# Projections in two 64-row halves and two sweeps inside the step, in an attention and gated-cell layer

### What does this kernel compute?

```python
# x: (4, 1024, 256); 16 heads of 16; all float32. b below is one of the 4 batches.
mod = (silu(c) @ wmod).reshape(4, 6, 1, -1)          # sa, ca, ga, sb, cb, gb
h = layernorm(x) * (1 + ca) + sa
Q, K, V = heads(h @ Wq.T + bq), heads(h @ Wk.T + bk), heads(h @ Wv.T + bv)
probs = softmax(Q @ K.T / 4)                         # per batch and head, 1024 x 1024
out = (probs * col_scale) @ V                        # col_scale: 0.5 for key 0, else 1
x = x + ga * (out @ Wo.T + bo)
h = layernorm(x) * (1 + cb) + sb
for xt in h:                                         # a scan over the 4 batches, state c (1024, 256)
    ft = sigmoid(xt @ wf.T + c @ uf.T + bf)
    it = sigmoid(xt @ wi.T + c @ ui.T + bi)
    gt = tanh(xt @ wc.T + c @ uc.T + bc)
    c = ft * c + it * gt
x = x + gb * tanh(h @ wo.T + c @ uo.T + bo)
```

### Which lines change?

The projections of the steps (`qk`, `v`, `wo`, `gate`, `pre`) are no longer contractions over 128 rows. Each product is cut in two by rows (64 and 64) and in two by output columns (256 and 256), and the two column halves go to two banks, `scoresT_pair`. In the first sweep column half t takes row half t, for all products; in the second sweep it takes the other row half, after the first sweep's semaphore. So the number of matmuls and of weight loads of a feature projection goes from 6 to 24, of a token projection from 12 to 24, each with 256 columns moving. A projection now takes two banks of the ring of four, and the score tiles stand around its sweeps. In every step the eight score tiles come before the values, and a transposing fill comes after the values. ScalarE copies the output from `acc` at the end of the step's exponentials, and evacuates a projection before the fourth exponential; VectorE evacuates it before the fourth maximum. The prologue and the tail keep the old projections.

```diff
@@ turn_of_banks
-            ring += [4 * i + n for n in range(4)]
-            if i in at and at[i] not in self.late:
-                ring.append(at[i])
+            ring += [4 * i, 4 * i + 1]
+            tiles = [4 * i + 2, 4 * i + 3]
+            if self.shares_ring(i):
+                pair = [at[i], at[i]]
+                ring += pair + tiles if self.by_halves(*at[i]) else tiles + pair
+            else:
+                ring += tiles
@@ tensor
+            def project_by_halves(dst, moving, swap):
+                for n, (weights, features) in enumerate(moving):
+                    for t in range(2):
+                        g = slice(TILE * (t ^ swap), TILE * (t ^ swap) + TILE)
+                        one = mm(dst[:, t, :], weights(t)[g], features(t)[g], start=(swap, n) == (0, 0),
+                                 stop=(swap, n) == (1, len(moving) - 1))
+                return one
+
+            def feature_products(et, operands):
+                rows_of = slice(et * P, (et + 1) * P)
+                for hi, lo, u in operands:
+                    for dt in range(DT):
+                        for w, f in ((w_hi, hi), (w_hi, lo), (w_lo, hi)):
+                            yield (lambda t, w=w, u=u, dt=dt: w[:, u, dt, rows_of],
+                                   lambda t, f=f, dt=dt: f[:, dt, t * D:(t + 1) * D])
+
+            def token_products(u, k):
+                for dt in range(DT):
+                    for f, w in ((f_hi, w_hi), (f_hi, w_lo), (f_lo, w_hi)):
+                        yield (lambda t, f=f, dt=dt: f[:, dt, (2 * k + t) * P:(2 * k + t + 1) * P],
+                               lambda t, w=w, dt=dt: w[:, u, dt, :])
+
+            def project(ph, name, k, swap):
...
+                if swap == 1:
+                    pe.wait_ge(first_sweep, sweeps[ph.b, name, k])
+                project_by_halves(dst, list(products), swap).then_inc(full if swap else first_sweep, 1)
@@ tensor, steps
                 for i in range(STEPS):
-                    for n in range(4 if ph.in_a_row(i) else 2):
+                    has_values = prior or i >= LAG
+                    halves = ph.shares_ring(i) and ph.by_halves(*ph.at[i])
+                    for n in (0, 1):
                         exponents(ph, i, n)
+                    if halves:
+                        project(ph, *ph.at[i], swap=0)
                     if maxima_run(ph, i):
                         for n in (0, 1):
                             max_scores(ph, i, n)
-                    if prior or i >= LAG:
-                        weigh_values(ph, i)
-                    if not ph.in_a_row(i):
+                    if halves:
+                        exponents(ph, i, 2)
+                        max_scores(ph, i, 2)
+                        project(ph, *ph.at[i], swap=1)
+                        exponents(ph, i, 3)
+                        max_scores(ph, i, 3)
+                    else:
                         for n in (2, 3):
                             exponents(ph, i, n)
-                    if maxima_run(ph, i):
-                        for n in (2, 3):
-                            max_scores(ph, i, n)
-                    if i in ph.at:
+                        if maxima_run(ph, i):
+                            for n in (2, 3):
+                                max_scores(ph, i, n)
+                    if has_values:
+                        weigh_values(ph, i)
+                    if i in ph.at and not halves:
                         fill(ph, *ph.at[i])
@@ scalar, steps
-                    first_tiles = 4 if ph.in_a_row(i) else 2
-                    exponentials(ph, i, range(first_tiles))
+                    halves = ph.shares_ring(i) and ph.by_halves(*ph.at[i])
+                    ahead = 3 if halves else 4
+                    exponentials(ph, i, range(ahead))
+                    if halves:
+                        evacuate(ph, *ph.at[i])
+                    exponentials(ph, i, range(ahead, 4))
                     if i % KT == LAG - 1 and (prior or i >= KT):
                         evacuate_output(ph, i // KT)
-                    exponentials(ph, i, range(first_tiles, 4))
-                    if i in ph.at:
+                    if i in ph.at and not halves:
                         evacuate(ph, *ph.at[i])
@@ vector, steps
+                    ahead = 3 if ph.shares_ring(i) and ph.by_halves(*ph.at[i]) else 4
                     if maxima_run(ph, i):
-                        for n in range(4):
+                        for n in range(ahead):
                             maximum(ph, i, n)
                     if i in ph.at:
                         evacuate(ph, *ph.at[i])
+                    if maxima_run(ph, i):
+                        for n in range(ahead, 4):
+                            maximum(ph, i, n)
```

More of the change, by code:

```diff
@@ L92 @@
 FEATURES = ("oT", "hT", "h2T")
+PROJECTIONS = ("qk", "v", "wo", "gate", "pre")
 BY_ACT = ("maxT", "oT", "hT", "h2T", "qk", "gate", "mod_rows")
@@ L114, in __init__ @@
         self.places = [self.place(n) for n in range(len(self.plan))] if self.by_turns else []
-        late = [(name, k) for i, name, k in self.plan if i is not None and not maxima_run(self, i)]
-        self.late = late
+        self.late = [(name, k) for i, name, k in self.plan if i is not None and not maxima_run(self, i)]
+        self.at = {step: (name, k) for step, name, k in self.plan}
         self.ring = self.turn_of_banks()
         self.features = [(name, k) for _, name, k in self.plan if name in FEATURES]
-        self.at = {step: (name, k) for step, name, k in self.plan}
     def of_steps(self):
@@ L153, in turn_of_banks, with shares_ring, by_halves, second_turn @@
             return []
-        at = {i: (name, k) for i, name, k in self.plan}
+        at = self.at
         ring = []
         for i in range(STEPS):
-            ring += [4 * i + n for n in range(4)]
-            if i in at and at[i] not in self.late:
-                ring.append(at[i])
+            ring += [4 * i, 4 * i + 1]
[5 more added lines that the diff above has]
+                ring += tiles
         assert all(isinstance(user, int) for user in ring[-TURNS:])
         return ring
-    def in_a_row(self, i):
-        return i - 1 not in self.at or self.at[i - 1] in self.late
+    def shares_ring(self, i):
+        return i in self.at and self.at[i] not in self.late
+    def by_halves(self, name, k):
+        return not self.by_turns and name in PROJECTIONS and (name, k) not in self.late
     def turn(self, user):
         n = self.ring.index(user)
+        return (n - len(self.ring)) % TURNS, self.ring[n - TURNS] if n >= TURNS else None
+    def second_turn(self, user):
+        n = self.ring.index(user) + 1
         return (n - len(self.ring)) % TURNS, self.ring[n - TURNS] if n >= TURNS else None
@@ L314, in adaln_layer @@
         halves = nc.dram_tensor("halves", (BATCH, 2, PIECES, D, L), F32, kind="Internal").ap()
-        scoresT = [pb(f"scoresT{i}", [P, HALF]) for i in range(TURNS)]
+        scoresT_pair = [pb(f"scoresT{i}", [P, 2, HALF]) for i in range(TURNS // 2)]
+        scoresT = [scoresT_pair[i // 2][:, i % 2, :] for i in range(TURNS)]
         scores = [pb(f"scores{i}", [P, HALF]) for i in range(BANKS)]
@@ L347, in adaln_layer @@
         pv_done = sem("pv_done")
+        first_sweep = sem("first_sweep")
         acc_used = sem("acc_used")
@@ L396, in adaln_layer @@
         before, first, mid, last, after = phases()
+        halved = [(ph.b, name, k) for ph in (first, *map(mid, range(1, BATCH - 1)), last)
+                  for _, name, k in ph.plan if ph.by_halves(name, k)]
+        sweeps = {projection: n + 1 for n, projection in enumerate(halved)}
         def q_of(slot, h):
@@ L416, in bank, with two_halves @@
                 return scores[ph.late.index((name, k)) % BANKS]
+            if ph.by_halves(name, k):
+                return scoresT_pair[ph.turn((name, k))[0] // 2][:, :, 0:D]
             return scoresT[ph.turn((name, k))[0]]
+        def two_halves(ap):
+            return ap if len(ap.shape) == 3 else by_token(ap)
         def qk_before(ph, name):
@@ L451, in take_turn @@
                 place, prior = ph.turn(user)
+                if not isinstance(user, int):
+                    place, prior = ph.second_turn(user)
                 if prior is None:
@@ L457, in take_turn @@
                     wait_read(ph, *prior)
-                return scoresT[place]
+                return scoresT[ph.turn(user)[0]]
             def exponents(ph, i, n):
@@ new lines, in token_products @@
+            def token_products(u, k):
[4 more added lines that the diff above has]
+            def project(ph, name, k, swap):
+                dst = bank(ph, name, k)
+                if swap == 0:
+                    take_turn(ph, (name, k))
+                if name == "qk":
+                    th = k % 2
+                    if swap == 0:
+                        pe.wait_ge(split_features, ph.split("hT", 2 * th + 1))
```

(31 more changed lines are left out.)

### What did one profiled run look like?

How to read it: one execution, slowest core, us unless ns; L and a number is a source line. 1 busy time by engine, 2 the same in 40 slices (tenths; PEclk the granted TensorE clock), 3 DMA queues, 4 the chain that set the end, 5 groups by cost and what they waited for, 6 DMA issues and landing times.

```text
span 1050.6 us, 16566 instructions
## 1 busy us (share of the span) xinstructions
PE 998.5 (95%) x5840; PEld 502.1 (48%) x5840; DVE 826.7 (79%) x1524; ACT 653.7 (62%) x1231; POOL 296.6 (28%) x414
## 2 busy tenths in 40 slices
PE   5899999999999999999999999999999999999893
PEld 4654444433344444454354454555444345554782
DVE  6488977899899888887998887676788996631578
ACT  3106777677777767767767767555676776566142
POOL 4123443345153433000543413020441112102600
PEclk9967999999999999999998999999999999999997
DMA  6933124122512331121512421021312110001504
GB/s 248 181 100 76 40 79 124 37 76 46 121 33 71 92 117 31 44 77 36 117 32 72 136 87 54 9 74 36 78 32 72 32 32 2 12 32 63 228 1 160
DMA packets 58146, 78.56 MB, mean 75 GB/s; under 512 B 20816, under 2 KB 39120, under 8 KB 57040
## 3 DMA queue, kind: packets, MB, share of 16 engines
q1 hardware_dynamic: 57872, 77.11, 25.7%
q10 hardware_dynamic: 192, 0.39, 0.3%
HBM read 44.97 MB, written 27.26 MB: 69 GB/s over the span
## 4 chain that ended last, share of the span: by engine, by line
PE 84%; DVE 11%; DMA 2%; issue 1%; ACT 1%; ACTq 0%; SPq 0%; DVEq 0%
PE acc L488 23%; PE scoresT L469 18%; PE scores L446 15%; DVE max_half L824 7%; PE scoresT L503 5%; PE scoresT L505 4%; PE scoresT L504 4%; PE scoresT L513 2%; PE scoresT L522 2%; PE scoresT L515 2%; PE scoresT L514 2%; PE scoresT L549 2%; PE scores L503 1%; PE scores L505 1%; PE scores L504 1%
## 5 line engine op out<-in xcount | busy, mean ns | idle before, releaser
L824 DVE TENSOR_REDUCE max_half<-scores 128x1 f32<-128x512 f32 x1024 | 645.1, 682 | 135.5 <-PE scores L446 134.6
L705 ACT ACTIVATE probs<-scoresT 128x512 f32<-128x512 f32 x1024 | 546.5, 600 | 192.6 <-PE scoresT L469 191.2
L446 PE MATMUL scores<-stack 48*128 48x512 f32 x1024 | 282.0, 439 | 15.4 <-DVE max_half L824 11.5
L488 PE MATMUL acc<-probs,v_now 128*32 128x512 f32 x2048 | 274.9, 609 | 0.0
L469 PE MATMUL scoresT<-stack 51*128 51x512 f32 x1024 | 261.0, 480 | 2.0 <-ACT probs L705 1.4
L469 PEld LDWEIGHTS scoresT<-stack 51*128 51x128 f32 x1024 | 106.5, 186 | 219.4 <-ACT probs L705 182.0
L446 PEld LDWEIGHTS scores<-stack 48*128 48x128 f32 x1024 | 138.7, 190 | 118.2 <-DVE max_half L824 106.4
L488 PEld LDWEIGHTS acc<-probs,v_now 128*32 128x32 f32 x2048 | 40.7, 108 | 78.7 <-issue 48.0
L1287 POOL TENSOR_SCALAR max_parts<-neg_max 128x16 bf16<-128x16 f32 x31 | 6.3, 203 | 241.5 <-DVE neg_max L833 223.8
L503 PE MATMUL scoresT<-f_hi,w_hi 128*128 128x512 f32 x134 | 59.6, 445 | 4.7 <-DVE f_lo L892 4.7
L1173 POOL TENSOR_SCALAR f_hi<-whole 128x512 fp32r<-128x512 f32 x36 | 22.8, 633 | 138.9 <-ACT whole L738 116.9
(11 more groups left out here) (220 smaller groups left out, 968.5 us busy)
## 6 DMA issues: line engine op xcount, KB each, us to landing
stack<-halves SPq DMA_DIRECT2D x378, 64.0 KB, 2.9
halves<-parts SPq DMA_DIRECT2D x32, 512.0 KB, 2.8
x<-in_x SPq DMA_DIRECT2D x4, 1024.0 KB, 8.0
xn<-in_x SPq DMA_DIRECT2D x3, 1024.0 KB, 6.0
x_spill<-x SPq DMA_DIRECT2D x3, 1024.0 KB, 4.3
pre_spill<-attn SPq DMA_DIRECT2D x12, 256.0 KB, 2.0
stack<-pre_spill SPq DMA_DIRECT2D x3, 1024.0 KB, 6.9
probs<-x_spill SPq DMA_DIRECT2D x12, 256.0 KB, 9.6
```

Source lines behind the costliest of these rows:

```text
L446: mm(scores[m % BANKS][:, :], q_of(slot, h)[0:STACK, kt * P:(kt + 1) * P], k_of(slot, h)[0:STACK, kh * HALF:(kh + 1) * HALF], start=True, ...
L488: one = mm(acc[j:j + 32, :], v_now[:, kt, head * VW:head * VW + 32], probs[:, step % (LAG + 1), h, qh * HALF:(qh + 1) * HALF], start=(kt = ...
L705: run(probs[:, step % (LAG + 1), h, qh * HALF:(qh + 1) * HALF], scoresT[ph.turn(m)[0]], ACT.Exp).then_inc(exp_done, 1)
L824: v.tensor_reduce(max_half[:, hp % 2, col:col + 1], scores[m % BANKS][:, :], AX.X, ALU.max).then_inc(scores_used, 1)
```

### What were the times without the change?

| what | value |
|---|---|
| time, median of 3 runs | 1054.33 us (1051.63 to 1062.95) |
| profiled execution, its own time | 1052.47 us |
| its span in the trace | 1050.6 us |
| TensorE matmul (PE) busy | 998.5 us, 95% |
| VectorE (DVE) busy | 826.7 us, 79% |
| ScalarE (ACT) busy | 653.7 us, 62% |
| chain that ended last | PE 84%, DVE 11%, DMA 2% |
| granted TensorE clock, mean | 0.975 of full speed |
| DVE busy in the stretch 170 to 280 us | 96.09 of 110 us |
| DVE busy in the stretch 630 to 660 us | 22.78 of 30 us |

### What was predicted before the run?

TensorE, 84% of the chain, was taken to bound the steps touched. Counting 30 us saved on projections and 10 us on transposes, 1054 - 40 = 1014 us, 8 times in 10 between 988 and 1056 us.

### What happened to the run time?

Slower: a run takes 4.9% more time than it did.

The changed kernel takes 1106.34 us (median; 1098.92 to 1113.31) against 1053.85 us before: the ratio is 1.049, with a 95% interval of 1.0406 to 1.0574. It is about 52 us slower, and the prediction had it 40 us faster. The profiled execution took 1113.31 us; its span is 1111.5 us.

The account below looks back on a forecast made before the run.

Parts of the forecast that it names:

- lose one stretch, 20 us: TensorE, roughly 95 transpose steps: one fewer stretch of one array use, each about 0.21 us beyond its columns; 10 us counted.
- VectorE's 2.7 us of maxima: Each step: four maxima of 682 ns; VectorE busy 96 of 110 us in the first phase, so some steps soon wait.
- The gain of a projection: TensorE, 96 projection steps: four stretches of array use become two, saving 0.42 us each, 40 us; 30 us counted.
- The tie to the evacuation: A projection's two banks tie the next step's first tile to the evacuation, but the values, about 1 us, stand between.
- The rival named for a slower outcome: Projections' instruction count: pairs at 0.19 not 0.12 us add 0.9 us each, 86 us, ending at 1100 us; slower chance 0.18.

### Why was the prediction wrong?

**The main cause of the measured outcome is the order of the score tiles.** In every step without a projection, all eight tiles now come before the values. `scores` has three banks, so the fourth tile of a step waits until VectorE has taken the maximum (0.68 us) of the first, and the values stand behind it in TensorE's order. In a step with a transpose they start 1.94 us into the step instead of 0.68 us. VectorE finishes its four maxima about when the values end and has no new tile until the next step. This order alone, put into the kernel before for TensorE and ScalarE with nothing else changed, took 1098.05 us, a ratio of 1.0434, of the 1.049 of the whole change. With only the fourth tile moved behind the values, the changed kernel took 1071.17 us instead of 1106.34 us.

**The step that failed** is the one by which the roughly 95 steps with a transpose "lose one stretch, 20 us": a saving, of which 10 us were counted as reaching the end. The stretch is saved: values and tiles change places once less. But a step of `norm` grew from 2.93 to 3.53 us, and the steps with a transpose lost 48.6 us in sum. The prediction did set VectorE's 2.7 us of maxima beside the step, but as a sum of work: whoever is busy less than the step's time does not hold it up. The maxima are also a hand-over through three banks. With two tiles, values, two tiles, a maximum had the 1 us of the values to free a bank; with four tiles in a row it had none. The prediction put this wait at nothing. It also saw nothing happen in the steps without a fill. They lost 15.4 us, part of it by the longer stretch at the lower clock; with the order alone, at nearly the clock of before, they lost 9.0 us, and TensorE's idle time before their score tiles, for banks of the maxima, went from 5.0 to 17.5 us.

**In the steps with `hT`, `oT` or `h2T` a second bank is handed over late.** Of the 48.6 us, these 36 steps make 14.6 us. Where one follows another, the second pair of `scoresT` tiles needs the bank of the transposed tile of the step before, and in the new order the values no longer stand ahead of this pair while ScalarE copies that tile out. In an `h2T` step of the changed kernel the copy ends at 438.58 + 0.78 = 439.36, the pair starts at 439.41 and the values at 440.35, 1.93 us into the step:

```profile
438.42 0.51 PE L495 MATMUL scoresT<-stack 51*128 51x512 f32 x2
438.58 0.78 ACT L829 ACTIVATE whole<-scoresT,modT 128x512 f32<-128x512 f32 x1 [1.03 <-PE acc L514]
...
439.41 0.50 PE L495 MATMUL scoresT<-stack 51*128 51x512 f32 x2 [0.24 <-ACT whole L829]
...
440.35 1.07 PE L514 MATMUL acc<-probs,v_now 128*32 128x512 f32 x8
```

With the fourth score tile behind the values these steps still take 11.9 us more than in the kernel before, so that move does not cure them.

**The gain of a projection was named rightly and mis-sized.** The prediction gave each of 96 steps 0.42 us, 40 us, and let 30 us reach the end. Only 89 of them got the sweeps. A `qk` step that follows another fell from 3.91 to 3.63 us, so 0.28 us. The pairs of half matmuls do run side by side, 0.12 us apart; but in that step the tiles around the sweeps still cost 0.32 to 0.34 us at three places (648.24 to 648.58, 649.50 to 649.82, and 650.53, the last tiles, to 650.87) where 512 columns took 0.24 us from 649.26 to 649.50. (In other steps the second of these places took 0.24 us, too.) Over all 60 steps of `qk` and `gate` the gain is 11.9 us. The 36 steps of `v`, `wo` and `pre` lost 6.2 us.

**The tie to the evacuation, waved away because "the values, about 1 us, stand between", is real.** The argument holds where ScalarE evacuates, in a `qk` step of the changed kernel (648.24 to 651.87): the next step's first tile waits for nothing. VectorE evacuates only after three maxima, and the score tiles of a `v` step now come 1.00 us into the step (423.34 to 424.34), so the evacuation ends after the values do. In the lines of the changed kernel the next step's tile starts at 427.32, just after the evacuation's end at 426.58 + 0.68 = 427.26, though the values began at 425.95 and take some 1.0 us:

```profile
425.95 1.07 PE L514 MATMUL acc<-probs,v_now 128*32 128x512 f32 x8
426.58 0.68 DVE L1039 TENSOR_TENSOR v_next<-scoresT,rows 128x512 f32<-128x512 f32 x1
...
427.32 0.50 PE L495 MATMUL scoresT<-stack 51*128 51x512 f32 x2 [0.30 <-DVE v_next L1039]
```

**The rival named for a slower outcome was the wrong one.** It was the number of instructions: 24 matmuls and 24 loads for a projection, a pair after 0.19 us, 1100 us in all. The time came out near that by chance, since pairs take 0.12 us. With the values back between the tiles, the kernel took 1094.24 us with the sweeps and 1097.04 us with whole projections, ratios of 1.0384 (1.0304 to 1.0464) and 1.0399 (1.0319 to 1.0479) to the kernel before.

**The parts of the change hold each other in place.** For the pairs of banks, each fill, a transpose too, takes two turns of the ring of four. The second tile of the next step then falls on the bank whose exponential comes last in the step before. That is harmless while the values stand behind all tiles and give ScalarE a microsecond. With the values moved back between the tiles, that tile starts 0.42 us late, and the kernel still took 1094.24 us. With whole projections in that old order, going from two turns to one alone took the time from 1097.04 to 1071.62 us. So the new ring asks for the new order, and the new order makes TensorE and VectorE take turns.

**What stays open.** The clock makes some 6 of the 52 us, an estimate: the run after at a mean clock of 0.976 took 1098.92 us, 46 us more than the 1052.47 us of a run before at 0.975. Whether the change itself makes the stretch at the lower clock longer was not tried. With the fourth tile behind the values 1.7% remain. The waits for evacuations, by ScalarE in the steps with `hT`, `oT` and `h2T` and by VectorE behind `v`, `wo` and `pre`, are candidates, and no run took them apart. Nor does a run show why the tiles around the sweeps cost more than their columns.

### What carries over to other kernels?

Where two engines hand tiles over through a few banks, count the banks against the longest row of tiles in the producer's program: the tile that needs a bank back waits until the consumer is done with it, however low the consumer's busy share is (74% here), and all that stands behind it in order waits too. Long work that does not need the banks (here the values) belongs between the tiles, not behind them, if the other banks are free in time for that order: with two turns of the ring for each fill, the values back between the tiles still left 1094.24 us. A saving on the producer is worth the change of the step's period, so work out the earliest start of each item in the new order before counting it.

### What did the runs show of the hardware?

Two matmuls of 64 rows and 256 columns, in different row halves and banks, with a load of weights each, cost together 0.12 us, as one of 128 rows does: four instructions in 0.12 us, sustained over six pairs. The Trainium skill, TensorEngine Tiling (Array Packing), Key Properties, says that different tiles of the array can load and multiply in parallel; the trace agrees, with pairs at 648.58 and 648.70. The same section says that changing the tiling mode drains the engine. The trace shows a cost there, though not that it is a drain: the pair of score tiles behind the values, from 648.24 to 648.58, took 0.34 us, and the pair from 649.26 to 649.50, behind sweeps in the same row halves, 0.24 us.

Not expected was that a place behind other row-half tiles is not always free either: from the mixed pair at 649.50 to the second sweep at 649.82 it took 0.32 us, though nothing but row halves is in use there. In the last three phases about half of the steps with sweeps show 0.30 us or more at this place, and the others about 0.24 us. The runs do not show why.
